# Filler products in TensorE's planned gaps at the end of a four-layer graph kernel

### What does this kernel compute?

```python
# layer 0: gated graph network, three steps
A = (adj != 0).astype(x.dtype)
h = x
for i in range(3):
    m = einsum('bnd,de->bne', h, weight[i])
    aggr = einsum('bst,bsd->btd', A, m)
    h = _gru_cell(aggr, h, w_ih, w_hh, b_ih, b_hh)
x = _layernorm(x + h)
# layer 1: attention with 8 heads
h = (x @ proj_kernel + proj_bias).reshape(b, n, 8, 32)
logit = leaky_relu(lf[:, :, None, :] + ls[:, None, :, :], 0.2)
attn = softmax(where(G == 1, logit, NEG_INF), axis=2)
x = _layernorm(x + einsum('bijh,bjhc->bihc', attn, h))
# layers 2 and 3: attention with one head
h = einsum('bnf,fo->bno', x, W)
e = leaky_relu(s1[:, :, None] + s2[:, None, :], 0.2)
att = softmax(where(adj > 0, e, NEG), axis=1)       # layer 3: axis=-1
x = _layernorm(x + elu(einsum('bij,bjo->bio', att, h)))   # layer 3: no elu
```

### What does the change do?

The share of a planned gap that is filled goes from 0.9 to 0.7. Fillers are now added also before every TensorE task that is planned to end in the last 30,000 planned nanoseconds, as many as fit in 0.7 of the planned gap at 56 ns each (`SMALL_PRODUCT`). These late fillers are bf16 products, 128x128 with 128 columns, of `ident_b` with itself. The fillers ahead of the first task keep their own formula. The orders of the real tasks stay as they were.

```diff
@@ -109,7 +109,8 @@
 WINDOW = 50
-FILL = 0.9
+FILL = 0.7
+LAST_STRETCH = 30000
 CONSTS = 4300
 SMALL_PRODUCT = 56
 IDLE_PRODUCT = 213
@@ -408,7 +409,7 @@
         if not end:
 
             n = int((start - IDENT_READY) / (2 * IDLE_PRODUCT))
-        if n and not k:
+        if n and (not k or done["pe", part] > max(done.values()) - LAST_STRETCH):
             out.append(("fill", k, n))
         out.append(part)
         end, k = done["pe", part], k + (part[0] in ("agg", "turn"))
```

### What did one profiled run look like?

One profiled execution on the slowest core, in us unless ns is written; L12 is line 12 of the kernel. 1 busy time (PEld: TensorE's weight loads), 2 busy tenths in 40 slices (PEclk: granted clock), 3 DMA queues, 4 the chain that ended last, 5 costly groups with the idle time before them and its releaser, 6 DMA issues.

```text
span 402.4 us, 9109 instructions; the slowest of 8 cores (399.0 to 402.4 us)
## 1 busy us (share of the span) xinstructions
PE 381.0 (95%) x3222; PEld 356.3 (89%) x3224; DVE 267.5 (66%) x684; ACT 269.9 (67%) x760; POOL 193.6 (48%) x435
## 2 busy tenths in 40 slices
PE   7999999999999999999999999999999997888781
PEld 6999999999999999999999999999999985776660
DVE  3886624467557676777646668594746679998673
ACT  2353544445898766749758756657559989999853
POOL 3040224466405667675443546565653234746573
PEclk9999999999999999999999999999999999999886
DMA  7883000032000000303000000000000000000002
GB/s 200 241 252 107 0 2 2 0 94 77 19 2 2 2 2 0 93 29 93 2 29 2 0 2 2 2 0 29 28 29 2 2 2 1 2 2 1 2 27 79
DMA packets 14249, 14.70 MB, mean 37 GB/s; under 512 B 7253, under 2 KB 8829, under 8 KB 14205
## 3 DMA queue, kind: packets, MB, share of 16 engines
q1 hardware_dynamic: 14205, 14.13, 12.1%
HBM read 10.37 MB, written 2.10 MB: 31 GB/s over the span
## 4 chain that ended last, share of the span: by engine, by line
PE 84%; ACT 5%; DVE 5%; DMA 3%; issue 2%; POOL 0%; SPq 0%; POOLq 0%; DVEq 0%
PE gates_rz L865 11%; PE gates_rz L866 11%; PE gates_rz L867 11%; PE gates_ih L865 6%; PE gates_ih L867 5%; PE gates_ih L866 5%; PE node_bank L941 5%; PE att_bank L883 5%; PE att_bank L1088 3%; PE att_bank L1113 3%; PE node_bank L993 3%; PE att_bank L865 2%; PE att_bank L867 2%; PE att_bank L866 2%; PE att_bank L1096 2%
## 5 line engine op out<-in xcount | busy, mean ns | idle before, releaser
L780 POOL TENSOR_TENSOR hn<-h_feat,tr 128x256 f32<-128x256 f32 x48 | 36.5, 762 | 89.9 <-ACT tr L1164 89.9
L865 PE MATMUL gates_rz<-h_hi,whh_hi 128*128 128x256 f32 x192 | 58.4, 304 | 0.0
L865 PE MATMUL gates_rz<-u_hi,wc_hi 128*128 128x256 f32 x192 | 56.8, 296 | 0.2 <-DVE u_lo L1353 0.2
L866 PE MATMUL gates_rz<-h_lo,whh_hi 128*128 128x256 f32 x192 | 53.7, 280 | 0.0
L867 PE MATMUL gates_rz<-h_hi,whh_lo 128*128 128x256 f32 x192 | 53.6, 279 | 0.0
L866 PE MATMUL gates_rz<-u_lo,wc_hi 128*128 128x256 f32 x192 | 53.6, 279 | 0.0
L867 PE MATMUL gates_rz<-u_hi,wc_lo 128*128 128x256 f32 x192 | 53.6, 279 | 0.0
L1358 DVE SCALAR_TENSOR_TENSOR hn<-tr,hn 128x256 f32<-128x256 f32 x48 | 23.1, 482 | 41.9 <-ACT hn L1159 41.8
L1153 ACT ACTIVATE tr<-gates_rz,half_b 128x256 f32<-128x256 f32 x48 | 22.7, 473 | 38.1 <-PE gates_rz L867 37.5
L865 PEld LDWEIGHTS gates_rz<-u_hi,wc_hi 128*128 128x128 f32 x192 | 36.2, 188 | 1.5 <-issue 0.6
L1198 ACT ACTIVATE prob<-prob,mtop 128x128 f32<-128x128 f32 x96 | 37.2, 394 | 0.2 <-DVE mtop L1428 0.2
(11 more groups left out here) (245 smaller groups left out, 1264.0 us busy)
## 6 DMA issues: line engine op xcount, KB each, us to landing
h_feat<-in_xT SPq DMA_DIRECT2D x8, 256.0 KB, 4.7
x_in<-in_x SPq DMA_DIRECT2D x8, 256.0 KB, 5.9
again<-in_xT SPq DMA_DIRECT2D x7, 256.0 KB, 4.4
out<-result SPq DMA_DIRECT2D x7, 256.0 KB, 2.0
flat_rows<-sel SPq DMA_DIRECT2D x6, 256.0 KB, 5.9
adj_in<-in_adj SPq DMA_DIRECT2D x8, 128.0 KB, 6.1
y<-in_wT SPq DMA_DIRECT2D x2, 256.0 KB, 5.4
xn<-in_wih SPq DMA_DIRECT2D x2, 256.0 KB, 5.3
```

What stands on the lines that cost most here:

```text
L780: pool.tensor_tensor(dd[c][:], h_feat[r][:, c, :], nn[c][:], ALU.subtract).then_inc(d_ready[c], 1)
L865: pe.matmul(o, w_hi, x_hi, start=start, stop=False, skip_group_check=True)
L866: pe.matmul(o, w_hi, x_lo, start=False, stop=False, skip_group_check=True)
```

### How long did it take before?

| what | value |
|---|---|
| time, median of 3 | 404.69 us (404.39 to 404.98) |
| profiled execution: its own time | 404.23 us |
| its span (slowest core, core 0) | 402.4 us |
| spans of cores 0 to 3 | 402.4, 402.1, 401.6, 399.9 us |
| spans of cores 4 to 7 | 399.0, 401.4, 400.9, 401.2 us |
| mean granted clock, cores 0 to 3 | 0.983, 0.989, 0.983, 0.990 |
| mean granted clock, cores 4 to 7 | 0.994, 0.990, 0.989, 0.987 |
| TensorE busy, core 0 | 381.0 us (95%), 3222 products |
| VectorE, ScalarE, GpSimd busy | 267.5, 269.9, 193.6 us |

### What was predicted before the run?

The last 25 us were taken as a latency chain, its TensorE part longer when the clock falls. At most 3.2 us saved, about 1 us overrun, net about 2 us off 404.7 us: 402.7 us, range 400.8 to 405.2 us.

### Faster or slower?

The edit hardly moved the run time (-0.44%).

The kernel with the late fillers takes 402.95 us, against 404.69 us before. The ratio is 0.9956, 95% interval 0.9939 to 0.9972: 1.7 us, or 0.4%, faster. The prediction was 402.7 us. The profiled execution took 402.41 us.

The account below looks back on a forecast made before the run.

Parts of the forecast that it names:

- three places: Core 0's last 25 us: block from 378.7 us, products from 388.7 us, last product; holding the clock saves 3.2 us at most.
- projections, 378.7 to 383.0 us: Core 0, block from 378.7 to 382.2 us: shrinks from 3.5 to about 2.0 us if the clock holds.
- products, 388.7 to 391.9 us: Core 0, products from 388.7 to 392.1 us, 3.4 us on the chain: perhaps 1.2 us go if the clock holds.
- last pair: Core 0, last product, 1.19 us after a gap of 1.93 us: loses some 0.5 us if the clock holds.
- the 3.4 us between the ends of cores 0 and 4: Core 4 ended at 399.0 us, core 0 at 402.4 us; the gap was taken to confirm the 3.2 us saving.
- overrun: Fillers running past the end of real gaps on the last chain: about 1 us estimated with 0.7 of each gap filled.
- one core or another would still lose its clock: In the last 25 us, some core may still lose its clock despite the fillers; no separate size given.
- The rival: Last chain: real gaps shorter or elsewhere, fillers twice as long at half clock; overruns add 3 to 4 us, 406 us; slower: 0.18.

### Why was the prediction right?

**The cause.** The kernel got 1.7 us faster (402.95 against 404.69 us) because TensorE kept its full clock through its last 25 us of work on every core. Before, five of the eight cores were granted 0.67 to 0.90 of it in 380 to 385 us, and two of the other three less than 0.85 somewhere between 385 and 395 us; after, all show 1.00. The stretch from a landmark product (the last transposition of a layer-1 output, at 368.7 us on core 0) to the end of the last pair of products took 25.2 to 28.2 us before, depending on the core, and takes 25.9 us on all cores after. With the late fillers left out and the smaller share at the start kept, the kernel took 405.26 us against 404.58 us, and the clock fell on several cores again. With the late fillers and the old start, the slowest of cores 4 to 7 took 400.6 us against 402.4 us, so the late fillers alone bring the gain there.

**What the clock costs.** The prediction said that the fall costs core 0 about 3.2 us in three places. Measured against core 4, which had the same work and kept its clock before, it is 28.21 - 25.23 = 2.98 us, in the three places that were named:

| place | forecast, us | core 0 before | core 4 before | difference, us |
|---|---|---|---|---|
| projections, 378.7 to 383.0 us | 1.5 | 4.32 | 2.90 | 1.42 |
| products, 388.7 to 391.9 us | 1.2 | 3.16 | 2.18 | 0.98 |
| last pair | 0.5 | 1.19 | 0.67 | 0.52 |

The 1.93 us gap that the prediction put ahead of the last pair lies ahead of the transposition before it; the pair itself waited 0.41 us. The prediction also read the 3.4 us between the ends of cores 0 and 4 as the same 3.2 us. Of these 3.4 us, 0.5 us was there before the tail began (the landmark stands at 368.65 us on core 0, at 368.13 us on core 4), and 2.98 us arose in it. The price shows beyond one execution: in 25 further executions of the kernel before, the cores with a mean granted clock of 0.994 took 399.6 us on average (33 cases), those with at most 0.984 took 402.6 us (39 cases).

The Trainium skill, page "TensorE: Matmul & The Clock Gate", section "Terms", describes a hardware block that watches how busy TensorE is and passes half or all of the clock. The trace agrees with the two levels: a pass took 0.12 us at a granted clock of 1.00 and 0.22 us at 0.50.

**What the fillers cost.** The prediction put the overrun at about 1 us. It is 25.90 - 25.23 = 0.67 us: right in kind, and forecast half as large again as it was. With only the 57 fillers ahead of 380 us it was 0.6 us, with only the 89 behind it 0.07 us. The early ones cost because the plan has gaps where the chip has none: four fillers ahead of the layer-2 product at 372.4 us delay it by 0.24 us, and before the change it had no idle time ahead of it. The late ones lie mostly in waits that do exist. The fillers take 56 ns each. The same page of the Trainium skill, section "Wait — 56ns, not 53.3ns?", gives 55 to 56 ns back to back for products of this size at the full clock, and 106 to 107 ns at half; the trace agrees for the full clock, and no run here shows these fillers at half.

**The sum.** 2.98 us won on core 0 and 0.67 us paid are 2.3 us. The span of that core went from 402.4 to 400.5 us, 1.9 us, because in the profiled execution after it came 0.4 us later to the landmark product (369.05 against 368.65 us). The prediction's "about 2 us" came out as 1.7 us. That it lies so close is in part luck: the saving was put 0.2 us too high and the overrun 0.3 us too high, which nearly cancel, and when a core reaches the landmark differs by some tenths between executions.

**One step missed.** The prediction allowed that one core or another would still lose its clock. None did, and neither did one with half as many fillers, where the stretch took 25.5 us on all cores. So the reserve that was kept for this was not needed, while the share of 0.7 was more than the clock needed in that execution.

**The rival.** The strongest case that the prediction made against itself ended at 406 us: real gaps shorter than planned, fillers twice as long at half clock, and so an overrun of 3 to 4 us. The overrun exists and is steep, but not at this share: with double the share the stretch took 32.3 us and the kernel 409.77 us against 404.58 us, at full clock all along. In the changed kernel the half clock never met the fillers: all eight cores show 1.00 from 375 to 395 us.

**Why the mean moved less than the time.** The metric is the slowest core, and which cores lose the clock changes with the execution: in 25 executions of the kernel before, each of the eight cores was the slowest two to four times. No run shows what decides it. The mean span fell by 1.1 us, the slowest by 1.9 us, and the core that had been first (core 4, 399.0 us) got 1.3 us later: 0.67 us by the fillers and 0.65 us because it reached the landmark later in that execution. What spread is left after, 399.0 to 400.5 us, is that of the arrival at the landmark (367.53 to 369.05 us).

**What stays open.** The smaller share at the start alone gave a ratio of 1.0023 (1.0009 to 1.0037). Its cause is open. At the same mean granted clock its cores ended 0.3 to 0.5 us later than those of before (400.1 against 399.6 us at 0.994, 402.9 against 402.6 us at 0.984 or less), which points away from the clock, but such means of 16 to 39 cases scatter by 0.1 to 0.2 us. With the start as before and the late fillers in, the ratio was 0.9974 (0.9948 to 0.9999), in a comparison where the cores 0 to 3 were later for all kernels, so the start's share of the whole cannot be fixed.

### What carries over to other kernels?

Where a tail is a chain of small products with waits, compare the cores of one execution: if those with a full granted clock end earlier by as much as the stretches at half clock cost, idle-time fillers can level them down to the best core, and the slowest core gains most. Put fillers only where the trace shows a wait, not where the plan does: 89 fillers in real waits cost 0.07 us and 57 earlier ones, some of them in gaps that only the plan had, 0.6 us. Start with a small share, since half of it held the clock as well here, at a stretch 0.4 us shorter, and double of it made the stretch 7.1 us longer than without fillers.

### What did the runs show of the hardware?

The clock fell after a stretch without any long pause. Windows of cores 0 and 4 of the kernel before (first core 0, then core 4):

```profile
core 0: us, PE busy (x) PEld busy (x) DVE busy (x) ACT busy (x) POOL busy (x), PEclk, DMA share, GB/s
...
378.00:379.00 1.00, 0.28 (x1) 0.31 (x2) 1.00 (x3) 1.00 (x6) 0.84 (x3) 0.73 0.00 0
379.00:380.00 1.00, 1.00 (x6) 1.00 (x6) 0.74 (x4) 0.82 (x5) 0.38 (x3) 0.50 0.00 0
...
381.00:382.00 1.00, 1.00 (x5) 0.91 (x5) 0.00 (x0) 0.67 (x2) 0.00 (x0) 0.56 0.00 0
382.00:383.00 1.00, 1.00 (x10) 0.93 (x9) 0.24 (x1) 0.81 (x3) 0.57 (x3) 1.00 0.00 0
```

```profile
375.00:380.00 5.00, 3.03 (x24) 2.44 (x23) 4.07 (x16) 4.82 (x19) 3.35 (x10) 1.00 0.00 0
```

In 375 to 380 us core 4 was busy for 3.03 us and kept 1.00; core 0 was busy for 3.04 us, with no idle time over 0.94 us ahead of a product, and lost it between 378 and 379 us. The work, the busy share and the pauses are the same; only the outcome differs, and in the execution with the late fillers left out core 4 was among those that lost it. On core 0 the clock came back just before 382 us, in a block of products without a pause that had begun at 378.72 us, so the price was paid by the very block of projections that followed the pauses: 1.4 us.
